# A transformer layer on eight cores: an eight-slot weight ring, the shared down projection moved last, and attention heads normalised by pairs

## What was changed

Gate and up chunks of the main instances go through a ring of eight slots, those of spill instances through two of their own; the 14 bf16 chunk copies are gone. Down weights have three slots; main ones are loaded on SyncE's queue, those of a spill instance by one indirect load from the bf16 copies in place of four from f32. Room comes from ACC: y1 in f32 is stored to DRAM (y1f) and read back at the end, and so is the shared expert's h (htd); the shared down projection runs after all instances, through seven PSUM banks, and ScalarE applies the final normalisation. In attention a head's numerator and denominator are copied out of PSUM, and one reciprocal and one product serve a pair of heads; the product with V lags the scores by two groups instead of one, and a row of the query extension is written to QTA straight from SBUF. The core's own x tiles are loaded and projected first. Output products of the first 15 pairs start before the last pair is ready.

```diff
-NPRE0, NPRE1, NPRE2 = 8, 28, 34
-PRE_GU = [(e, NF - 1) for e in range(NE)] + [(e, 5) for e in range(2, NE)]
-NPRE = 4 * NE + len(PRE_GU)
+NPRE0, NPRE = 8, 4 * NE
+RGU, RGO, RWD, RYG = 8, 2, 3, 3
...
+    def load_gu(e, k):
+        b = k % RGU
+        if k < RGU:
+            e.wait_ge(s_y1f[k], 16)
         else:
+            e.wait_ge(s_eu, v_done(*chunk_at(k - RGU)))
+        pos, fc = chunk_at(k)
+        r = 128 * (NF * (ORDER[pos - 1] if pos else NE) + fc)
+        e.dma_start(gu[b][:], WGU[r:r + 128, :]).then_inc(s_gu[b], 16)
+
+    def load_go(e, o):
+        if o >= RGO:
+            w, fc = (o - RGO) // NF, (o - RGO) % NF
+            e.wait_ge(s_eu, v_done(ORDER.index(NE + w) + 1, fc))
+        b = o % RGO
+        for h in range(2):
+            e.indirect_dma_start(
+                go[b][:, 2048 * h:2048 * (h + 1)], None, WGU_H,
+                IOA(spidx[:, 2 * o + h:2 * o + h + 1], 0),
...
     def load_down(e, pos, q):
-        d = 4 * pos + q
-        b = d % 2
+        d = 4 * (pos - 1) + q
+        b = d % RWD
...
-            for h in range(4):
-                e.indirect_dma_start(
-                    wd[b][:, 1408 * h:1408 * (h + 1)], None, WDN_Q,
+            e.indirect_dma_start(
+                wd[b][:], None, WDN_B, IOA(spidx[:, c:c + 1], 0),
...
@@ pool_program
+        own(0)
...
+        for t in range(2, NT):
+            own(t)
+        for j in range(3):
+            prev(j)
+        for c in range(8):
+            e.dma_start(wqT[:, 4096 * c:4096 * (c + 1)],
+                        WQT[:, 4096 * c:4096 * (c + 1)]
+                        ).then_inc(s_wq[c // 2], 16)
+            if 1 <= c < 6:
+                prev(c + 2)
...
+            if spilled(pos):
+                for q in range(RWD):
+                    load_down(e, pos, q)
+            for c in range(NF):
...
+                if spilled(pos):
+                    o = NF * (ORDER[pos - 1] - NE) + c + RGO
+                    if o < 3 * NF:
+                        load_go(e, o)
+                elif chunk(pos, c) + RGU < NF * (NE + 1):
+                    load_gu(e, chunk(pos, c) + RGU)
...
@@ sync_program
-        e.dma_start(QXD[:, 4, :], r_all).then_inc(s_qxw, 16)
-        e.wait_ge(s_qxw, 16)
...
+            elif 4 <= s < NH:
+                e.dma_start(QTA[s % 4][69:70, :], r_lo[32 + s:33 + s, :]
+                            ).then_inc(s_qxl[s % 4], 16)
...
+            if t >= 1:
+                e.wait_ge(s_gd, t)
+                e.dma_start(Y1F[128 * (t - 1):128 * t, :], ACC[t - 1][:]
+                            ).then_inc(s_y1f[t - 1], 16)
...
+            e.dma_start(HTD[fc], hst[fc % 2][:]).then_inc(s_hst[fc % 2], 16)
+        load_down(e, 1, 3)
+        for pos in range(2, NP):
+            if not spilled(pos):
+                for q in range(4):
+                    load_down(e, pos, q)
...
@@ pe_program, attention
-            if G >= 1:
-                s, g = (G - 1) // 9, (G - 1) % 9
+            if G >= 2:
+                s, g = (G - 2) // 9, (G - 2) % 9
...
                 if g == 0 and s >= 2:
-                    e.wait_ge(s_ao, s - 1)
+                    e.wait_ge(s_af, s - 1)
@@ pe_program, after the last instance
+        e.wait_ge(s_hl, 16)
+        for u in range(4 * NT):
+            t, q = u // 4, u % 4
...
+            for fc in range(NF):
+                i = e.matmul(psd[u % 7][:],
+                             hTs[:, TC * fc + 128 * t:TC * fc + 128 * (t + 1)],
+                             swd[q][:, 512 * fc:512 * (fc + 1)],
+                             start=(fc == 0), stop=(fc == NF - 1))
+            i.then_inc(s_sd, 1)
@@ dve_program, attention
+        def pair_scaled(p):
+            e.wait_ge(s_af, 2 * p + 2)
+            e.reciprocal(den[:], den[:]).then_inc(s_ar, 1)
+            e.wait_ge(s_ar, p + 1)
+            e.tensor_tensor(AOsb[p][:], num[:], den[:], ALU.mult
+                            ).then_inc(s_ao, 1)
...
+            for u in (2 * p, 2 * p + 1):
                 lo = 64 * (u % 2)
                 hi = 64 - lo
...
+                e.wait_ge(s_av, 9 * (u + 1))
+                e.tensor_copy(num[lo:lo + 64, :], AOps[u % 2][lo:lo + 64, :])
+                e.tensor_copy(den[lo:lo + 64, :], AOps[u % 2][hi:hi + 64, :]
+                              ).then_inc(s_af, 1)
@@ dve_program, the end
+        def final_added(t):
+            f = fin[t % 4]
...
+                e.tensor_tensor(fq, fq, psd[u % 7][:], ALU.add
+                                ).then_inc(s_sa, 1)
```

More of the change, by code:

```diff
@@ L157, in build_nc @@
     F = [sb(f"F{i}", 108544 + 2048 * i, [128, TC], BF16) for i in range(4)]
-    rec = [sb(f"rec{i}", 116736 + 4096 * i, [128, TC], F32) for i in range(2)]
+    num = sb("num", 116736, [128, TC], F32)
+    den = sb("den", 120832, [128, TC], F32)
     masks = sb("masks", 145408, [128, 256], BF16)
@@ L266, in build_nc @@
     s_kna = sem("kn_act")
-    s_wq = [sem(f"wq_ld{i}") for i in range(4)]
+    s_wq = [sem(f"wq_ld_then_spill_down_ld{i}") for i in range(4)]
     s_qwb = sem("qwb_scaled")
@@ L315, in build_nc @@
     s_rd = sem("route_dve")
-    s_gu = [sem(f"gate_up_ld{i}") for i in range(4)]
-    s_wd = [sem(f"down_ld{i}") for i in range(2)]
-    s_gt = [sem(f"gathered{i}") for i in range(2)]
+    s_y1f = [sem(f"y1_f32_stored{i}") for i in range(NT)]
+    s_gu = s_wo[1:]
+    s_go = s_wv[:RGO]
+    s_wdo = s_wq[:RWD]
+    s_wd = [sem(f"down_ld{i}") for i in range(RWD)]
+    s_gt = [sem(f"gathered{i}") for i in range(RYG)]
+    s_hst = [sem(f"shared_h_stored{i}") for i in range(2)]
+    s_hl = sem("shared_h_ld")
+    s_swd = s_wk
+    s_sd = sem("shared_down")
+    s_yl = s_qxl
     s_gtp = sem("g_transposed")
@@ L345, in build_nc, with spilled, v_done, wd_loads @@
     NP = NI + 1
+    NTH = {0: 0}
+    for inst in MAINS:
+        NTH[ORDER.index(inst) + 1] = inst + 1
+    def spilled(pos):
+        return pos > 0 and ORDER[pos - 1] >= NE
     def v_of(pos, fc):
         return 2 * fc if pos == 0 else 2 * NF + NF * (pos - 1) + fc
-    def v_done(k):
-        return 2 * (k + 1) if k < NF else k + 1 + NF
+    def v_done(pos, fc):
+        return v_of(pos, fc) + (2 if pos == 0 else 1)
     def m_of(pos, q, a):
[L355 to L371, removed]
+        return 16 * (pos - 1) + 4 * q + a
+    def wd_loads(d):
+        same = [i for i in range(d % RWD, d + 1, RWD)
+                if spilled(i // 4 + 1) == spilled(d // 4 + 1)]
+        return 16 * len(same)
+    def d_done(d):
+        return 4 * (d + 1)
+    def chunk(pos, fc):
+        return NF * NTH[pos] + fc
+    def chunk_at(k):
+        pos = ORDER.index(k // NF - 1) + 1 if k >= NF else 0
+        return pos, k % NF
     def col(pos):
@@ L383, in transposes, with tile_of @@
                            idb[:])
+    def tile_of(j):
+        return (j + NT) % NS
     def kv_of(s):
@@ L409, in squares @@
         return [(g - 2, 1), (g - 1, 0)]
[L412 to L418, removed]
     def pool_casts(e, first, last):
-        for i in range(first, min(last, NPRE)):
+        for i in range(first, last):
             if i >= 4:
                 e.wait_ge(s_wcx[i % 4], 16 * (i // 4))
-            dst, src = cast_parts(i)
-            e.dma_start(dst, src).then_inc(s_wcx[i % 4], 16)
+            e.dma_start(WDN_BQ[512 * i:512 * (i + 1), :],
+                        WDN_Q[512 * i:512 * (i + 1), :]
+                        ).then_inc(s_wcx[i % 4], 16)
@@ new lines, in load_go @@
+    def load_go(e, o):
[7 more added lines that the diff above has]
+                IOA(spidx[:, 2 * o + h:2 * o + h + 1], 0),
+                bounds_check=bound["gu"], oob_is_err=False
+            ).then_inc(s_go[b], 16)
+    def load_down(e, pos, q):
+        d = 4 * (pos - 1) + q
+        b = d % RWD
+        if d >= RWD:
+            e.wait_ge(s_ed, d_done(d - RWD))
+        inst = ORDER[pos - 1]
+        if inst >= NE:
+            c = 6 * NF + 4 * (inst - NE) + q
+            e.indirect_dma_start(
+                wd[b][:], None, WDN_B, IOA(spidx[:, c:c + 1], 0),
+                bounds_check=bound["wd"], oob_is_err=False
+            ).then_inc(s_wdo[b], 16)
+        else:
@@ L492, in pool_program, with own, prev @@
     def pool_program(e):
-        e.dma_start(xr[0][:], XT[0]).then_inc(s_xr[0], 16)
+        def own(t):
+            e.dma_start(xown[t][:], XT[NT + t]).then_inc(s_xo[t], 16)
+        def prev(j):
+            if j >= 3:
+                e.wait_ge(s_vmm, NT + j - 2)
+            e.dma_start(xr[j % 3][:], XT[j]).then_inc(s_xr[j % 3], 16)
+        own(0)
         for c in range(4):
@@ L497, in pool_program @@
         e.dma_start(idb[:], IDF).then_inc(s_idb, 16)
+        own(1)
         for c in range(4):
@@ new lines, in pool_program @@
+        for o in range(RGO):
+            load_go(e, o)
+        for c in range(3, NF):
+            if 5 <= c < 9:
+                g = c - 5 + RYG
+                gather(e, g // 4 + 1, g % 4)
+            load_gu(e, c + RGU)
+        for pos in range(1, NP):
+            if pos >= 2:
```

(185 more changed lines are left out.)

435 lines of the change are left out of this document (179 added, 256 removed).

## The program it belongs to

```python
# x: [1, 8192, 2048]
xq = rms_norm(x @ wq.T); xk = rms_norm(x @ wk.T); xv = x @ wv.T
scores = q @ k.T / 8 + alibi          # -inf outside 0 <= t - s <= 1024
x = layernorm(x + (softmax(scores) @ v) @ wo.T)

probs = softmax(x @ gate_w.T); gates = top 2 of 8, made to sum to 1
h = silu(x @ w_gate[e]) * (x @ w_up[e])            # d_ffn = 1408
routed = sum_e gates[:, e] * (h @ w_down[e])
shared = (silu(x @ sw_gate) * (x @ sw_up)) @ sw_down
y = layernorm(x + routed + shared)
```

## Baseline

| What | Value |
|---|---|
| PE, PEld busy | 1634.9 us (73%), 960.1 us (43%) |
| DVE, ACT, POOL busy | 734.3, 567.3, 346.4 us |
| K and V; then Q, to the first scores | 0 to 158 us; to 292 us, of which 12.2 us wait for the row of qx_b in QTA |
| attention | 292 to 700 us |
| output projection, y1, routing | 700 to 870 us |
| shared gate and up | 870 to 1104 us |
| shared down | 1104 to 1186 us |
| 11 instances | 1186 to 2150 us: 8 main ones 749 us together, 3 spill ones 215 us |
| final sum and layernorm | 2150 to 2240 us |
| reciprocal of a head's denominators, 64x1024 | x32, 6555 ns each |
| data moved, HBM read | 296.86 MB at 133 GB/s; 578.29 MB |

### Its profile

How to read it: one execution, slowest core, us unless ns; L and a number is a source line. 1 busy time by engine, 2 the same in 40 slices (tenths; PEclk the granted TensorE clock), 3 DMA queues, 4 the chain that set the end, 5 groups by cost and what they waited for, 6 DMA issues and landing times.

```text
span 2239.5 us, 26825 instructions; the slowest of 8 cores (2167.1 to 2239.5 us)
## 1 busy us (share of the span) xinstructions
PE 1634.9 (73%) x11613; PEld 960.1 (43%) x11668; DVE 734.3 (33%) x905; ACT 567.3 (25%) x768; POOL 346.4 (15%) x464
## 2 busy tenths in 40 slices
PE   4989878888888767866798687964767467863830
PEld 1434334444443333322346373644545354743610
DVE  2546646666665435000132020211111210211148
ACT  1213357767773011000000111112112111122110
POOL 2200000000000000300001111243112530244000
PEclk9999989988999888887899898975989588975975
DMA  8899697575859945699957896826976378834855
GB/s 140 142 162 112 75 134 88 63 88 74 99 73 202 123 81 95 63 129 124 141 108 149 207 190 147 187 85 113 213 164 195 53 150 210 177 117 76 183 191 181
DMA packets 71669, 296.86 MB, mean 133 GB/s; under 512 B 36464, under 2 KB 36848, under 8 KB 47536
## 3 DMA queue, kind: packets, MB, share of 16 engines
q0 software_dynamic: 60048, 263.56, 68.4%
q1 hardware_dynamic: 11504, 31.59, 4.4%
HBM read 578.29 MB, written 96.99 MB: 302 GB/s over the span
## 4 chain that ended last, share of the span: by engine, by line
PE 40%; DMA 25%; DVE 10%; another core or an unknown queue 10%; issue 6%; ACT 6%; POOL 3%; POOLq 0%; DVEq 0%; ACTq 0%; SPq 0%
PE pd L918 6%; DMA Ygt<-y1d,idxall 6%; DMA wd<-wdn_b 6%; PE pG L889 5%; PE pQ L692 5%; DVE rec L1320 4%; ACT F L977 4%; PE pU L898 4%; PE AOps L765 4%; PE pc L786 3%; DMA y1d<-ybf 3%; PE Sps L736 3%; PE pd L860 3%; DMA wd<-wdn,spidx 2%
## 5 line engine op out<-in xcount | busy, mean ns | idle before, releaser
L918 PE MATMUL pd<-wd,hT 128*128 128x0 bf16 x1936 | 245.4, 274 | 140.3 <-DMA wd<-wdn_b 71.5
L1407 DVE TENSOR_TENSOR hT<-gs,pU 128x512 bf16<-128x512 bf16 x121 | 83.2, 687 | 753.9 <-PE pU L898 607.6
L977 ACT ACTIVATE F<-Sps 128x1024 bf16<-128x1024 f32 x288 | 289.0, 1024 | 124.5 <-PE Sps L743 124.5
L999 ACT ACTIVATE gs<-pG 128x512 bf16<-128x512 f32 x143 | 85.1, 597 | 786.5 <-PE pG L889 468.5
L889 PE MATMUL pG<-ygT,gu 128*128 128x0 bf16 x1936 | 207.4, 256 | 55.0 <-issue 27.4
L1320 DVE RECIPROCAL rec<-AOps 64x1024 f32<-64x1024 f32 x32 | 209.8, 6555 | 115.2 <-PE AOps L765 115.2
L918 PEld LDWEIGHTS pd<-wd,hT 128*128 128x128 bf16 x1936 | 123.7, 101 | 263.5 <-DMA wd<-wdn_b 73.4
L898 PE MATMUL pU<-ygT,gu 128*128 128x0 bf16 x1936 | 196.1, 247 | 24.8 <-issue 24.5
L765 PE MATMUL AOps<-F,VA 128*128 128x512 bf16 (+3 forms) x768 | 189.9, 352 | 17.4 <-ACT F L977 3.7
L736 PE MATMUL Sps<-QTA,KTA 70*128 70x512 bf16 (+3 forms) x768 | 184.5, 344 | 12.2 <-DMA QTA<-qx_b 12.2
L889 PEld LDWEIGHTS pG<-ygT,gu 128*128 128x128 bf16 x1936 | 161.7, 105 | 66.7 <-DMA gu<-wgu 28.6
(11 more groups left out here) (186 smaller groups left out, 1560.8 us busy)
## 6 DMA issues: line engine op xcount, KB each, us to landing
gu<-wgu POOLq DMA_DIRECT2D x85, 1024.0 KB
wdn_b<-wdn POOLq DMA_DIRECT2D x32, 1408.0 KB, 33.0
wd<-wdn_b POOLq DMA_DIRECT2D x32, 1408.0 KB
wgu_b<-wgu POOLq DMA_DIRECT2D x14, 1024.0 KB, 50.7
gu<-wgu_b POOLq DMA_DIRECT2D x14, 1024.0 KB
wqT<-wqt POOLq DMA_DIRECT2D x8, 1024.0 KB, 49.5
woT<-wot POOLq DMA_DIRECT2D x16, 512.0 KB, 8.7
ACC<-xo SPq DMA_DIRECT2D x8, 1024.0 KB, 15.6
```

The source lines that it names most:

```text
L918: i = e.matmul(pd[m % 3][:].shape_from_register(shapes[1 + a]), hT[fc][:, 128 * a:128 * (a + 1)], wd[d % 2][:, 512 * fc:512 * (fc + 1)] .s ...
L977: e.activation(F[G % 4][:], Sps[G % 2][:], AF.Exp).then_inc(s_ae, 1)
L999: e.activation(gs[v % 2][:], pG[v % 2][:], AF.Silu).then_inc(s_es, 1)
```

## A guess before measuring

The prediction took the kernel as bound stage by stage, mostly by transfers and work standing in a row. Its terms summed to 335 us, 2,228 - 335 = 1,893; it predicted 1,890 us, range 1,800 to 1,980.

## Timing with the edit

The kernel now needs 15.5% less time.

The kernel after takes 1893.58 us (median of 10 runs, 1883.61 to 2014.91) against 2237.95 us (median of 10); the ratio is 0.8447, 95% interval 0.8405 to 0.8489. Some executions of either kernel, the profiled one of after among them, had one die at a lower granted clock and were longer, so the text tells how many us a kernel of the experiments takes more than after from medians without them, 1886.5 us for after. Both kernels are read here on core 7: span 1885.6 us after at a granted clock of 0.901, 2239.5 us before at 0.854.

A forecast was written before the change was run, and what follows sets the result against it.

The forecast's parts named there:

- The instances: Eleven instances: third slot, SyncE's queue and one indirect load take most down-weight waits; transfers then cap it, 964 to about 820 us, gain 140.
- Attention: Attention stage: early PSUM release, one reciprocal per pair, lag of two groups and no DRAM round trip of the row gain 60 us.
- Output projection: Output projection: 38 us of ybf waits behind casts go, but 8 MB of f32 stores and eight early chunk loads arrive; gain 15 us.
- Shared gate and up: Shared gate and up: 46 us of chunk waits go with the twelve casts and eight slots; 234 us becomes 180, gain 50.
- The end: Kernel end: shared down (82 us) and VectorE work (90 us) overlap, VectorE bound at about 11 us a tile, some 105 us; gain 65.
- Loading own tiles first: Loading the core's own tiles first: a gain of 5 us.

## Review

### Why the prediction was right in its total, and wrong in two of its steps

**The main cause.** The time fell from 2237.95 to 1893.58 us because work that had waited in turn now runs side by side, with nearly the same work: on core 7 transfers took 1,630 us of queue time before and 1,599 after, in a span 354 us shorter. The largest pieces that were isolated by undoing them are the eight chunk slots (with four the kernel took 1966.1 us against 1886.5, 80 more) and the early release of a head's PSUM together with the reciprocal for a pair (without both 1949.2 us, 63 more). The lag of the product with V gave about 17, at the edge of the noise, and a third down slot 13 to 30, by the way of comparing, which is not clear of it. The overlap of the shared down product with the final sums was not undone: the traces have 171 us for the two in a row and 110 us together. Nor were SyncE's queue, the single indirect load and the chunk copies that are gone, so their shares stay open.

**The instances, 140 us forecast, 125 found.** The step was that waits for down weights go, and that full queues then set the pace of a main instance. Both came, though TensorE, busy for 574 of the 651 us of the main instances, is nearly as full: the waits for main down weights went from 71.5 to 17.2 us, and the queues' busy share in a main instance from 0.82 to about 1.0, at 205 GB/s. The prediction credited the third slot, SyncE's queue and the single indirect load. The experiments give about half of the stage's gain to the ring of eight (by the median of the eight cores 938 us before, 827 after, 889 with four slots), because its loads run on through down products and the first 14 us of a spill instance: 212 GB/s there, 5 with four slots. With four slots the waits for chunks are 93.0 us in place of 12.3. With two down slots the wait for down weights was 75.0 us again, and the instances took 25 us more on core 7. What the other parts are worth alone is not shown.

**Attention, 60 us forecast, 116.5 found: the first step that failed.** It counted the 40 us that TensorE waited for a head's reciprocal and product, 12 us for the query row, which stands ahead of this stage, and little else. The early release and the pairing were worth far more: with the heads normalised out of PSUM again the stage took 397.1 us instead of 292.4, 75.5 us of it waits for the product, and 30 us longer matmul time at a granted clock of 0.87 in place of 0.99. The row of 40 us was small only because TensorE was slow at something else too, the product with V that followed its exponential by one group: given the lag of two alone, that row grew to 61.8 us and attention fell only from 408.9 to 389.8. The copies and the pair's reciprocal without the lag brought it to 331.5, both together to 292.4, where ScalarE's exponentials (280.6 us busy) and TensorE (291.4) are both full. The Trainium skill, "Perfetto Trace Analysis", section Matmul Optimizations, says that the matmul engine scales its power with use, so that matmuls should run back to back; the granted clock of this stage, 0.90 before with TensorE busy for 343 of 409 us and 0.99 after with 291 of 292, agrees.

**Output projection, a gain of 15 us forecast, a loss of 18 found: the second step that failed.** It took the casts for gone. The fourteen of gate and up chunks were, but 24 casts of down weights stayed, issued in attention, and attention had become 116 us shorter. They filled the queues to its end (share 1.01, 119 GB/s) and ran over: TensorE waited 24.8 us for the last woT tile, and 21.2 us behind a store of y1 in bf16 that took 42.6 us to land, where the median one took 3.4. Moving six of the casts behind the projection took the stage from 186.8 to 129.6 us; the f32 stores of y1 and the early chunk loads, which the prediction feared, stayed in, and TensorE was busy for 122.3 us of it, so they cost 7 us at most. But the kernel took 1894.73 us, no gain: the instances grew by 43 us on core 7, where they now waited for chunks that stand behind the casts. For the same reason the 105 us that the old normalisation adds to attention cost the kernel only 63: the projection behind it shrank to 133.7 us. The Trainium skill, "DMA: Bandwidth & Descriptors", section Issuing engines are not separate DMA queues, says that transfers of all issuing engines share the same 16 DMA engines and interleave; the two stages agree, as SyncE's loads of ACC took 74.3 us to land (median) beside GpSimd's casts, 15.6 before, and 13.5 with the six casts moved.

**Shared gate and up, 50 us forecast, 61 found.** The step named the casts and the slots together. Four slots are enough without casts: the stage took 168.8 us. With eight slots and six casts in it, it took 171.3, and before, with four slots and twelve casts, 234.5. Twelve casts with eight slots were not run.

**The end, 65 us forecast, 61 found.** The step was that VectorE sets the pace at about 11 us a tile. It took 10.1 us a tile (1804.65 to 1814.75 us from one tile's statistics to the next), and the wait for the stored h added 11.3 us ahead of it.

**Loading own tiles first, 5 us.** The start became 8 us shorter, 6 of them the wait for the query row, which fell from 12.2 to 6.2 us and which the prediction had counted in attention. Some 2 us remain for the order of the loads, too little to tell: over cores 4 to 7 the start took 277.4 to 284.0 us.

**The total was met by luck.** On core 7 the terms missed by +62 us (attention with the row), -33 (output projection), -15 (instances), +11 (shared gate and up), -4 (the end) and -3 (order of the loads), together 18 us more than the 335 forecast. The medians moved by 344 us, 9 more than forecast, and the forecast started from 2,228 us, the median of three runs, where ten runs gave 2,238; the 9 and the 10 us cancel, and 1,893 was met within 1 us. The forecast of the total deserves less credit than its steps at the end and in the shared stage.

### What to carry to other kernels

Price a wait that holds a buffer by the whole loop it stands in, not by its row: where two limits lie close together, removing one lets the other's row grow, and only both together free the stage. When a stage gets shorter, look for the background transfers that were hidden in it; they move to the next stage, and moving them again moved most of the wait along. Once queues are full in the heaviest stage, ask for slots deep enough that loads run on through the stages beside it, which would leave the queues idle.

### What was not expected of the hardware

A VectorE reciprocal of 128x1024 f32 from SBUF took 6,540 ns, and one of 64x1024 from PSUM 6,555 ns. So one reciprocal for a pair halves the work; the source changed with the partitions, and the two were not varied apart. Each copy of 64x1024 out of PSUM took 1.22 us.

In attention after, where 22 casts of down weights from f32 to bf16 inside DRAM were issued and 8 loads of woT, the queues moved 119 GB/s, counted in bytes written, at a share of 1.01; the mix of main instances reached 205 GB/s at the same share. Moving six of the casts out of attention lowered the share there from 1.01 to 0.68 on core 7 and hardly changed the rate (119 to 115 GB/s); a cast then took 18.9 us to land (median) instead of 55.1. The kernel with two down slots, run on the same chip as the one with the casts moved, had 1.01 at 118 GB/s, so the chip is not the reason. A full share did not mean that the bytes needed all of it.
